# Where GpSimd issues its indirect transfers in the draining steps of a software pipeline

### What does this kernel compute?

```python
h = tok(x, W, b)                                  # 64 sequences of 93 tokens, 128 wide
h = h + attn(layernorm(h))                        # 8 heads, causal
hn = layernorm(h)
top_vals, top_idx = top_k(hn @ gate_weight.T, 2)
routing_w = softmax(top_vals)
mask = any(top_idx[:, :, None] == arange(E), axis=1)
hid = silu(einsum('td,efd->tef', hn, w1))
h_mean = einsum('tef,te->ef', hid, mask) / counts
y_mean = einsum('ef,edf->ed', h_mean, w2)
out = h + einsum('tk,tkd->td', routing_w, y_mean[top_idx])
```

### What does the change do?

In steps 17 and 18 GpSimd issues two indirect transfers at the end of each slot, where it issued all eight at the start of slot 0. In step 19 it issues five at the start of slot 0 and three at the end of slot 1. In step 20 it still issues eight at the start of slot 0, and in the steps up to 16 two at the end of each slot.

```diff
--- before.py
+++ after.py
@@ -1057,8 +1057,10 @@
 
             def step(t, u, f):
                 for s in range(GB):
-                    if f.scat and not f.norm and s == 0:
+                    if f.scat and not f.gate and s == 0:
                         scatter(t - 5, u, 0, 2 * GB)
+                    if f.scat and f.gate and not f.attn and s == 0:
+                        scatter(t - 5, u, 0, 5)
                     if f.norm and s == 2:
 
 
@@ -1095,8 +1097,10 @@
                         wait(pool, xnT_hi_done, t)
                         nc.gpsimd.tensor_tensor(xnT_lo[1 - u][:, :], xnT[:, :], xnT_hi[1 - u][:, :].bitcast(F32), ALU.subtract)\
                             .then_inc(xnT_lo_done, 1)
-                    if f.scat and f.norm:
+                    if f.scat and f.attn:
                         scatter(t - 5, u, 2 * s, 2)
+                    if f.scat and f.gate and not f.attn and s == 1:
+                        scatter(t - 5, u, 5, 3)
 
             def scatter(g, u, first, count):
```

### Where does the old version spend its time?

The page is one execution under the profiler, slowest core; times in us unless marked ns, Lnnn a source line. Parts: engine busy times, 40 slices in busy tenths (PEclk is TensorE's granted clock), DMA queues, the critical chain, the costliest instruction groups (busy, mean ns, idle before and its releaser), DMA issues. The chain is left out here.

```text
span 844.4 us, 20971 instructions
## 1 busy us (share of the span) xinstructions
PE 752.6 (89%) x6670; PEld 696.4 (82%) x6670; DVE 615.9 (73%) x1621; ACT 468.9 (56%) x1021; POOL 383.3 (45%) x408
## 2 busy tenths in 40 slices
PE   5577999999999999999999999999786318999987
PEld 5466999999999999999999999977675208999983
DVE  2145778888888888888888888899573145888865
ACT  3345566656566665656666566555333107899950
POOL 3442243666556565555656556545241552222200
PEclk9787999999999999999999999999898658999989
DMA  6321123332112112111212211050000022222205
GB/s 190 99 72 46 47 72 117 102 104 64 48 47 66 47 47 65 50 46 46 68 46 50 65 48 48 19 208 20 10 15 6 19 69 73 64 62 62 62 17 145
DMA packets 42246, 53.89 MB, mean 64 GB/s; under 512 B 13651, under 2 KB 28947, under 8 KB 41680
## 3 DMA queue, kind: packets, MB, share of 16 engines
q1 hardware_dynamic: 26304, 37.13, 15.5%
q0 software_dynamic: 13120, 14.05, 6.0%
q10 hardware_dynamic: 2768, 2.00, 0.8%
HBM read 42.69 MB, written 10.26 MB: 63 GB/s over the span
## 5 line engine op out<-in xcount | busy, mean ns | idle before, releaser
L1106 POOL DMA_INDIRECT expert_rows<-hn,slot x128 | 167.7, 1310 | 92.5 <-DVE slot L951 59.9
L1043 POOL TENSOR_TENSOR x_lo<-x_raw,x_hi 128x752 fp32r<-128x752 f32 x64 | 114.9, 1795 | 151.7 <-ACT x_hi L667 151.7
L831 DVE SCALAR_TENSOR_TENSOR qkv<-ps,taps,qkv 128x368 f32<-128x368 f32 x192 | 114.0, 594 | 86.2 <-ACT qkv L675 84.6
L675 ACT ACTIVATE qkv<-ps,taps 128x372 f32<-128x372 f32 x192 | 108.6, 567 | 90.1 <-PE ps L408 89.8
L834 DVE SCALAR_TENSOR_TENSOR qkv<-ps,taps,qkv 128x364 f32<-128x364 f32 x192 | 114.6, 597 | 6.8
L406 PE MATMUL ps<-x_hi,wtok_hi 128*128 128x376 f32 x256 | 95.3, 372 | 11.3 <-DVE wtok_lo L811 9.0
L500 PEld LDWEIGHTS psO<-vrow,probT 93*93 93x93 f32 x1024 | 93.5, 162 | 4.7 <-ACT probT L700 3.2
L500 PE MATMUL psO<-vrow,probT 93*93 93x65 f32 x1024 | 93.9, 245 | 2.0 <-ACT probT L700 1.1
L407 PE MATMUL ps<-x_lo,wtok_hi 128*128 128x376 f32 x256 | 89.1, 348 | 0.0
L408 PE MATMUL ps<-x_hi,wtok_lo 128*128 128x376 f32 x256 | 89.0, 348 | 0.0
L576 PE MATMUL psO<-wout,attnT 128*93 128x128 f32 x512 | 70.6, 283 | 18.6 <-ACT attnT L746 15.8
(11 more groups left out here) (160 smaller groups left out, 1620.7 us busy)
## 6 DMA issues: line engine op xcount, KB each, us to landing
x_raw<-in_x SPq DMA_DIRECT2D x64, 376.0 KB, 3.2
w1s<-in_w POOLq DMA_DIRECT2D x8, 512.0 KB, 4.9
w<-in_w SPq DMA_DIRECT2D x4, 1024.0 KB, 10.3
xs<-expert_rows SPq DMA_DIRECT2D x54, 64.0 KB, 1.8
xs<-expert_rows POOLq DMA_DIRECT2D x54, 64.0 KB, 2.1
out<-resid SPq DMA_DIRECT2D x16, 160.0 KB, 2.4
expert_rows<-hn,slot POOLq DMA_INDIRECT x128, 3.5
qkv<-in_w_tok ACTq DMA_DIRECT2D x4, 256.0 KB, 6.7
```

The source lines that it names most:

```text
L675: nc.scalar.activation(qkv[u][:, k, :, :], psP[(k + 1) % 2][:, 0:GT].rearrange("p (b n) -> p b n", n=NT), ACT.Copy, scale=taps[:, k, 2:3]) ...
L831: nc.vector.scalar_tensor_tensor(dst[:, :, 1:NT], src[:, :, 0:NT - 1], taps[:, k, 1:2], dst[:, :, 1:NT], ALU.mult, ALU.add).then_inc(tap1_ ...
L1043: nc.gpsimd.tensor_tensor(x_lo[u][:, 0:PIECE], x_raw[u][:, :], x_hi[u][:, 0:PIECE].bitcast(F32), ALU.subtract)\
L1106: nc.gpsimd.indirect_dma_start(rows, bass.IndirectOffsetOnAxis(slot[1 - u][:, c:c + 1], 0), hn[1 - u][:, c % GB, :], None)\
```

### How long did it take before?

| | before |
|---|---|
| time, median of 3 runs | 845.18 us (844.15 to 845.42) |
| profiled execution | 846.1 us |
| its span | 844.4 us |
| PE busy | 752.6 us (89%) |
| DVE busy | 615.9 us (73%) |
| ACT busy | 468.9 us (56%) |
| POOL busy | 383.3 us (45%) |
| indirect transfers on POOL | 128, 167.7 us busy, 1310 ns each |
| stretch 622 to 698 us: PE busy | 33.4 us of 76 us |

### Did it help?

The changed kernel takes 822.96 us (median of 4 runs, 821.14 to 825.17), against 845.08 us for the kernel before (median of 4 runs, the three of before and one beside the new profile). The profiled execution took 821.97 us with a span of 820.3 us, 24.1 us shorter than the span before.

What follows compares the result with a forecast made beforehand. The prediction took the draining steps to be bound by a chain through GpSimd, nothing being saturated. Waits of 4.2, 5.6 and 4.6 us sum to 14.4 us, plus 1 to 2 us after idling: 829.5 us, between 826.5 and 833.

Steps and rivals of the forecast that it cites:

- direction: Whole kernel: forecast faster with chance 0.96, no change 0.02, slower 0.02.
- mechanism: Draining steps 17 to 19: GpSimd issues eight indirect transfers before veps though mv is ready; moving transfers behind wins 14.4 us.
- The waits: Steps 17, 18 and 19: veps starts 4.2, 5.6 and 4.6 us earlier, all on the path setting the end.
- The postponed transfers: GpSimd's idle time: six take 9.5 us with over 20 us before the next slots; last three end about 4 us before.
- the feared way to a slower kernel: Draining steps: late postponed transfers hold back hn or last slots, cost 1.58 us twice more at the end; some 848 us, chance 0.02.
- the term for TensorE's clock: TensorE after idle gaps: output product takes 2.02 us behind 6.97 us idling; shorter gaps may win 1 to 2 us more.

### Why was the prediction wrong?

The direction and the mechanism held; the time did not. Forecast were 829.5 us and a range of 826.5 to 833 us, measured were 822.96 us.

**The main cause** of the gain is GpSimd's order of work in the draining steps. The second LayerNorm's small operations stood behind a run of eight indirect transfers, though their input was ready, and ScalarE's hn, TensorE's next products and the following slots all waited for them. Moving transfers behind them shortened the three steps by 4.39, 5.81 and 4.89 us, 15.1 us together. With the change in step 19 alone the kernel took 838.75 us against 843.36 us, 4.6 us of its 4.9 us; with steps 17 and 18 alone 828.87 us, 14.5 us. On top come about 5 us of TensorE's clock: while TensorE idled in the waits of steps 17 and 18, its granted clock fell to 0.50.

**The waits** were forecast as 4.2 + 5.6 + 4.6 = 14.4 us and are 15.1 us. In steps 17 and 18 the start of veps, the first small operation on the statistics mv, was put 0.3 us behind mv and is 0.1 us behind it. In step 19 the forecast's own figures, 670.22 less 665.5, give 4.7 us, and 4.9 us were measured. That step held.

**The postponed transfers** were to fit into GpSimd's idle time. They do: over 20 us were forecast from veps to the next slots in steps 17 and 18, and 23.8 and 20.3 us passed. The last of the six ends 12.6 and 9.0 us ahead of those slots, the last of the three 4.0 us ahead, as forecast. ScalarE's idle time ahead of hn still ends with the shift in all three steps (2.86, 1.81 and 6.10 us of it), so the feared way to a slower kernel, with late transfers holding up hn or the last slots, did not occur.

**The step that failed** is the term for TensorE's clock: "part of that may go too; I estimate 1 to 2 us more". It is 5.1 us. The forecast looked at one slow product behind one gap, 2.02 us, where the same product takes 1.11 us at full rate. The gaps however cost whole stretches at the lower level: in the kernel before the granted clock was 0.50 from 600 to 605 us, about 0.66 from 618 to 623 us and 0.51 from 639 to 643 us, and in the changed kernel 1.00 from 580 to 639 us. TensorE's work in those stretches takes longer, like the output product, and what waits for it starts later. With the order of step 17 alone put back the kernel took 830.59 us: the two slow stretches at 598 and 617 us returned, and the steps grew by 7.9 us, of which the wait is 4.4 us. With the waits kept and TensorE given matrix products nobody needs in the gaps of steps 17 and 18, step 17 was 2.4 us shorter in all three traces, just the part that the waits leave unexplained, and the statistics of step 18 came 5.71 us after its slots in all three, as in the changed kernel, against 6.77 us before. For the 1.65 us behind the gap of step 18 the filler gave 1.66 us in one trace; in two others the clock fell all the same and the step grew by 7.4 us, so for this part the cause rests on that one trace and on the traces of the kernel before and after. In time the filler won nothing dependable: five of ten runs took 838.7 to 840.3 us and five 846.8 to 850.4 us, and with about 60% of the filler none took less than 842.9 us, against 843.4 to 843.8 us for the kernel before.

The Trainium skill, "TensorE: Matmul & The Clock Gate", section "What's actually happening", states that the throttled rate is the default and that activity releases it, with two levels only. This case's rows agree with both levels: the same output product takes 1.11 us at 1.00 and 2.02 us at 0.50. They don't always agree with the release: in an execution with the filler TensorE was busy for 27.66 of 31 us and the granted clock was 0.50 over that stretch.

**What is left**: 22.1 us measured, 20.2 us in steps 17 to 19. The remaining 1.9 us are within the interval of the ratio (19.5 to 24.3 us by 845.08 us times its ends) and no experiment places them. The kernel before took 843.36 us (median of 15) beside the later runs; against that the changed kernel's 822.96 us would be 20.4 us less, which is the steps' 20.2 us. So they may well be the chance of the four runs of before. In the two profiled executions the fill of the pipeline, which the change doesn't touch, differed by 2.76 us: the granted clock from 40 to 60 us was 0.83 before and 1.00 after. In the seven other traces, of kernels that vary only the steps behind it, that part ended anywhere from 580.1 to 582.1 us, against 582.96 us here. So it differs between executions, and no part of it is counted as a gain of the change. Of the 6.5 us by which the forecast was off, then, 0.7 us come from the waits, about 3.6 us from the clock (5.1 against the middle of the estimate), and some 2 us from what isn't placed. The clock term alone would have been enough to miss the range: 845.18 - 14.4 - 5.1 = 825.7 us.

### What carries over to other kernels?

In an engine's queue, put the short operation on which another engine's chain hangs ahead of bulk issue work that nobody awaits soon, above all in draining steps: all the transfers at the head of the step cost 4 to 6 us a step here, where two at the end of each slot, as the kernel before issues them while the pipeline is full, left GpSimd waiting for the statistics and not the statistics for GpSimd. When a change removes idle time of TensorE ahead of a product, read the granted clock of the windows behind the gap, and count the whole stretch at the lower level, not one product. And measure the steps of a pipeline from an event to the next one of its kind, so that differences from the fill don't get counted as gain.

### What did the runs show of the hardware?

The clock's answer to a gap isn't fixed. The kernel before, with filler (matrix products that nobody needs) in TensorE's gaps, was profiled in two executions. Behind gaps of 2.62 and 2.63 us, TensorE ran on at 1.00 in the first execution (635 to 650 us) and fell to 0.50 in the second. There it stayed at 0.50 although TensorE was busy for 27.66 of the next 31 us (with the shorter filler, behind a gap of 4.66 us, it was 0.51 over the same 31 us, 27.51 of them busy), while the kernel before regained 1.00 after 4 to 5 us behind gaps of 5.68 and 6.97 us. The durations bear the record out, with three output products in a row at 2.02, 2.00 and 1.99 us, where they take 1.11, 1.11 and 1.08 us in the first. The Trainium skill, "TensorE: Matmul & The Clock Gate", section "Seeing it yourself", warns that the clock gate's trace events can be unreliable and that it has been seen stuck at a low setting; here the durations rule out a mere fault of the record, and the level was 0.50. Filler work that is meant to hold the clock can therefore lose: the time of that kernel went from 838.7 to 850.4 us in ten runs, a spread of 11.6 us, against 4.0 us for the kernel before in fifteen.
